# Two-layer graph network on one core: first gather step from raw node features, other order of loads and stores around the stage ends

## The edit

The first step's 1024 rows are gathered from the raw input `x` instead of `node0`, half by half, as soon as the indices are there. TensorE transposes each tile, ScalarE copies it out of PSUM, TensorE multiplies it by W_up, and ScalarE writes the scaled result back into slot 0. The second slot-0 index load moves from `edges0` into `prepare`. The receivers (`dst`) and run starts are loaded right behind the stores of the table rows, ahead of the length block; `vec` no longer waits for the table to be stored. In the last loop of `edges0`, at the last but one slot, the third product of the MLP goes ahead of the sums. At the end of `edges0` all three last `p_tab` blocks are stored first, then the node rows; the block's end no longer waits for the row stores of its first part, whose wait is joined to `last_st`.

```diff
@@ prepare
-        x_t += [w["gx"][:, u].rearrange("p t f -> p (t f)")[:, 0:XT] for u in range(SLOTS)]
+        x_t += [emb[:, 0:XT]] + [w["gx"][:, u].rearrange("p t f -> p (t f)")[:, 0:XT] for u in range(1, SLOTS)]
+        turned = acc[:, at + cols + 6 * TILES:at + cols + 6 * TILES + 4 * P]
...
+        raw_tiles = [w["gx"][:, 0, 4 * c:4 * c + 4, :] for c in range(2)]
+        ps_turn, ps_raw = (ps_m[:, 1, 4 * b:4 * b + 4, :] for b in range(2))
@@ sync
                 load_rows_t(e, by_sync[0])
+                load_idx(0)
                 e.dma_start(length, ...)
...
                 store_rows(5)
                 store_rows(6)
+                e.dma_start(dst_i[:], a["dst"]).then_inc(ld_dst, 16)
+                e.dma_start(start_i, a["start"][:, 0:LTILES // 2].to_broadcast([P, LTILES // 2])).then_inc(ld_dst, 16)
                 e.wait_ge(len_st, 16 * 3)
                 e.dma_start(narrow, dram["length"]).then_inc(ld_len, 16)
-                e.dma_start(dst_i[:], a["dst"]).then_inc(ld_dst, 16)
-                e.dma_start(start_i, a["start"][:, 0:LTILES // 2].to_broadcast([P, LTILES // 2])).then_inc(ld_dst, 16)
-                e.wait_ge(tab_st, 16 * NG)
                 e.dma_start(vec, a["vec"]).then_inc(ld_vec, 16)
...
+                for sem in raw_landed:
+                    e.wait_ge(sem, 16 * 4)
+                e.dma_start(w["idx"][:, 0, :], a["src"].bitcast(u32)[:, SLOTS * TPS:(SLOTS + 1) * TPS])\
+                    .then_inc(w["idx_in"][0], 16)
@@ scalar
+                def turn_out(c):
+                    e.wait_ge(raw_mm, 2 * c + 1)
+                    e.activation(turned, ps_turn.rearrange("p t f -> p (t f)"), ACT.Copy).then_inc(raw_ok, 1)
+
+                def raw_out(c):
+                    e.wait_ge(raw_mm, 2 * c + 2)
+                    e.activation(raw_tiles[c], ps_raw, ACT.Copy, scale=float(MUL) ** -0.5).then_inc(raw_ok, 1)
...
                 for g in range(NG):
                     node_rows(g)
+                for c in range(2):
+                    turn_out(c)
+                    raw_out(c)
                 for s in range(early):
                     square(s)
@@ gpsimd
+                e.wait_ge(w["idx_in"][0], 16)
+                e.sem_inc(gate, 1)
+                for c in range(2):
+                    gather_step(e, w["idx"], a["x"], w["gx"], raw_landed[c:c + 1], 0, range(4 * c, 4 * c + 4))
                 e.wait_ge(tab_st, 16 * NG)
                 e.sem_inc(gate, 1)
-                for u in range(SLOTS - 1):
+                for u in range(1, SLOTS - 1):
@@ tensor
+                def turn(c):
+                    e.wait_ge(raw_landed[c], 16 * 4)
+                    if c == 0:
+                        e.wait_ge(g_own, 8)
+                        e.wait_ge(tab_ok, NG - 1)
+                    for t in range(4):
+                        last = e.transpose(ps_turn[:, t, :], raw_tiles[c][:, t, :], k["ident"][:])
+                    last.then_inc(raw_mm, 1)
+
+                def raw_rows(c):
+                    e.wait_ge(raw_ok, 2 * c + 1)
+                    for t in range(4):
+                        last = e.matmul(ps_raw[:, t, :], turned[:, t * P:(t + 1) * P], w_up[:], start=True, stop=True)
+                    last.then_inc(raw_mm, 1)
+
+                for c in range(2):
+                    turn(c)
+                    raw_rows(c)
                 for s in range(early + 2):
                     widen(s)
@@ edges0, sync
-                def store_end(part, tiles, rows_st):
+                def store_rows(part, tiles):
                     columns = slice(tiles.start * P, tiles.stop * P)
-                    for t in range(tiles.start, tiles.stop):
-                        e.wait_ge(p_even, 2 * UNITS + 1 + t)
-                        e.wait_ge(p_odd, 2 * UNITS + 2 + t)
-                        e.dma_start(p_g[:, NT - END + t, :], v["p_buf_e"][:, t, :]).then_inc(pad_st, 16)
...
-                store_end(0, TWO, pad_st)
-                store_end(1, ONE, k["last_st"])
+                for t in range(END):
+                    e.wait_ge(p_even, 2 * UNITS + 1 + t)
+                    e.wait_ge(p_odd, 2 * UNITS + 2 + t)
+                    e.dma_start(p_g[:, NT - END + t, :], v["p_buf_e"][:, t, :]).then_inc(pad_st, 16)
+                store_rows(0, TWO)
+                store_rows(1, ONE)
...
-                e.wait_ge(pad_st, 16 * (4 + END))
+                e.wait_ge(pad_st, 16 * (2 + END))
@@ edges0, tensor
                         j, h = i * SLOTS + u, u % 2
+                        early_weights = last and u == SLOTS - 2
+                        if early_weights:
+                            e.wait_ge(plain_ok, j + 1)
+                            layer0_third(e, w, mlp, 1 - h, j + 2)
                         e.wait_ge(half_ok, j + 1)
                         e.wait_ge(acc_own, j + 1)
                         sums(h, 0)
-                        e.wait_ge(plain_ok, j + 1)
-                        layer0_third(e, w, mlp, 1 - h, j + 2)
+                        if not early_weights:
+                            e.wait_ge(plain_ok, j + 1)
+                            layer0_third(e, w, mlp, 1 - h, j + 2)
@@ second layer, sync
-                e.wait_ge(k["last_st"], 32)
+                e.wait_ge(k["last_st"], 64)
```

More of the change, by code:

```diff
@@ L365, in prepare @@
         wide_mm, centre_ok = (m.sem(n) for n in ("wide_mm", "centre_ok"))
+        raw_in = m.sem("raw_in")
+        raw_landed = (raw_in, w["landed"][0])
+        raw_mm, raw_ok = (m.sem(n) for n in ("raw_mm", "raw_ok"))
+        raw_tiles = [w["gx"][:, 0, 4 * c:4 * c + 4, :] for c in range(2)]
+        ps_turn, ps_raw = (ps_m[:, 1, 4 * b:4 * b + 4, :] for b in range(2))
         def load_rows_t(e, g, lo=0, hi=XT):
@@ L373, in _, with load_idx @@
             def _(e):
+                def load_idx(u):
+                    e.dma_start(w["idx"][:, u, :], a["src"].bitcast(u32)[:, u * TPS:(u + 1) * TPS])\
+                        .then_inc(w["idx_in"][u], 16)
                 load_rows_t(e, 0, 0, SPLIT)
                 load_rows_t(e, by_sync[0])
+                load_idx(0)
                 e.dma_start(length, a["length"].rearrange("e (q n) -> (e q) n", q=WIDE)).then_inc(ld_len, 16)
@@ L378, in _ @@
                     load_rows_t(e, g)
-                for u in range(SLOTS):
-                    e.dma_start(w["idx"][:, u, :], a["src"].bitcast(u32)[:, u * TPS:(u + 1) * TPS])\
-                        .then_inc(w["idx_in"][u], 16)
+                for u in range(1, SLOTS):
+                    load_idx(u)
                 for name in ("w0", "w1", "w2", "b0", "b1"):
@@ L482, in _ @@
                 e.dma_start(dram["key_row"], key_r).then_inc(row_st, 16)
+                e.wait_ge(raw_ok, 4)
             @block.gpsimd
@@ L760, in __init__, with whole_step @@
         self.cols = [c[:, tiles] for c in whole.cols]
+def whole_step(u):
+    return 16 * (TPS - 4 if u == 0 else TPS)
 def edges0(nc, a, k, dram, w, later, v, mlp, left):
@@ L836, in steps @@
                         if not last and u >= idx_from:
-                            e.wait_ge(landed[u], i * (16 * TPS) + 16 * TPS)
+                            e.wait_ge(landed[u], i * (16 * TPS) + whole_step(u))
                             load_idx(i * SLOTS + (u + SLOTS), u)
@@ L857, in _ @@
                     e.dma_start(emb[:, 1 - h, :], dram["emb"][:, (h + 3) * HALF:(h + 4) * HALF]).then_inc(emb_in[1 - h], 16)
-                for u in range(SLOTS - 2):
-                    early_idx(u)
+                early_idx(1)
                 store_powers(e, dram, k, mlp["emb_st"], 1)
@@ L879, in _ @@
                 store_tables(UNITS - 1)
-                def store_end(part, tiles, rows_st):
+                def store_rows(part, tiles):
                     columns = slice(tiles.start * P, tiles.stop * P)
-                    for t in range(tiles.start, tiles.stop):
-                        e.wait_ge(p_even, 2 * UNITS + 1 + t)
-                        e.wait_ge(p_odd, 2 * UNITS + 2 + t)
-                        e.dma_start(p_g[:, NT - END + t, :], v["p_buf_e"][:, t, :]).then_inc(pad_st, 16)
                     e.wait_ge(x1_ok, UNITS + part + 1)
                     e.dma_start(x1_g[:, NT - END + tiles.start:NT - END + tiles.stop, :], v["x1_e"][:, tiles, :])\
-                        .then_inc(rows_st, 16)
+                        .then_inc(k["last_st"], 16)
                     e.wait_ge(t_ok, UNITS + part + 1)
                     e.dma_start(dram["x1_t"][:, LAST + columns.start:LAST + columns.stop], v["x1_te"][:, columns])\
-                        .then_inc(rows_st, 16)
+                        .then_inc(k["last_st"], 16)
                 flag = left.flag(e, "sync")
-                store_end(0, TWO, pad_st)
-                store_end(1, ONE, k["last_st"])
+                for t in range(END):
[4 more added lines that the diff above has]
+                store_rows(1, ONE)
                 e.wait_ge(later_ld, 16 * N_LATER)
@@ L1424, in run @@
             if name == "sync":
```

(2 more changed lines are left out.)

## The computation

```python
def layer0(node_feats, edge_vec, edge_length, senders, receivers):
    Y1 = SQ3 * edge_vec / (norm(edge_vec) + 1e-12)
    h = silu(radial_embedding(edge_length) @ mlp_w0 + mlp_b0)
    h = silu(h @ mlp_w1 + mlp_b1)
    w = (h @ mlp_w2 + mlp_b2).reshape(-1, 4, MUL)
    s, v = node_feats[:, :MUL], node_feats[:, MUL:].reshape(-1, MUL, 3)
    xs = s @ W_up0 / MUL ** 0.5
    xv = einsum('nmc,mk->nkc', v, W_up1) / MUL ** 0.5
    ss, vv = xs[senders], xv[senders]
    m0, m1 = w[:, 0] * ss, w[:, 1][:, :, None] * ss[:, :, None] * Y1[:, None, :]
    m2, m3 = w[:, 2][:, :, None] * vv, w[:, 3] * (einsum('emc,ec->em', vv, Y1) / SQ3)
    ...   # segment sums by receiver, two output products
def layer1(x, src, dst, edge_type):
    ...   # per edge: MLP by type on [x[src], x[dst]], sigmoid score, sum by dst, then a GRU cell
x = layernorm(x + layer0(x, edge_attr, edge_weight, src, dst))
x = layernorm(x + layer1(x, src, dst, edge_type))
```

## The kernel as it stood

| | |
|---|---|
| time, median of 3 runs | 2168.35 us (2165.23 to 2169.37) |
| the profiled execution | 2169.41 us, span 2167.6 us |
| TensorE matmul / weight load busy | 1771.0 us / 1422.0 us |
| VectorE / ScalarE / GpSimd busy | 1470.1 / 1334.1 / 1594.2 us |
| DMA busy, first four of 40 slices | 8, 5, 2, 2 tenths |
| mean granted TensorE clock | 0.896 of full |
| GpSimd gathers | 831 in each layer |

### Profiler output for the unedited kernel

The page is one execution under the profiler, slowest core; times in us unless marked ns, Lnnn a source line. Parts: engine busy times, 40 slices in busy tenths (PEclk is TensorE's granted clock), DMA queues, the critical chain, the costliest instruction groups (busy, mean ns, idle before and its releaser), DMA issues. The chain is left out here.

```text
span 2167.6 us, 43589 instructions
## 1 busy us (share of the span) xinstructions
PE 1771.0 (82%) x9979; PEld 1422.0 (66%) x9979; DVE 1470.1 (68%) x3716; ACT 1334.1 (62%) x4373; POOL 1594.2 (74%) x1691
## 2 busy tenths in 40 slices
PE   6898999999999999999867876767677666767766
PEld 3676766667667666666647766666666666666656
DVE  6775655555555555556546787777777877877877
ACT  6786877877777777777534555454454544444444
POOL 6777777777777777777657777777777777777773
PEclk7899999999999999999988998887887888887888
DMA  8522332332332332322267855455555455454452
GB/s 294 125 56 64 85 78 75 84 77 76 83 80 74 82 81 73 87 76 77 75 201 202 232 126 121 114 119 115 115 115 120 110 120 116 110 124 109 114 121 52
DMA packets 220620, 236.11 MB, mean 109 GB/s; under 512 B 72860, under 2 KB 162888, under 8 KB 220139
## 3 DMA queue, kind: packets, MB, share of 16 engines
q0 software_dynamic: 53184, 109.45, 22.6%
q1 hardware_dynamic: 79419, 70.25, 10.5%
q10 hardware_dynamic: 87968, 55.87, 10.4%
HBM read 190.83 MB, written 44.57 MB: 109 GB/s over the span
## 5 line engine op out<-in xcount | busy, mean ns | idle before, releaser
L655 POOL DMA_INDIRECT gp<-p_tab_d,idx x831 | 787.7, 948 | 278.4 <-issue 247.2
L655 POOL DMA_INDIRECT gx<-node_d,idx x831 | 795.0, 957 | 266.6 <-issue 261.1
L747 ACT ACTIVATE msg<-ws,y 128x32 f32<-128x32 f32 x2448 | 539.6, 308 | 76.1 <-DVE ws L723 75.6
L1020 PEld LDWEIGHTS ps_a<-hot,msg 128*128 128x128 f32 x3324 | 413.0, 199 | 195.8 <-DVE msg L732 107.5
L2050 PE MATMUL ps_e<-win,hot_x 128*128 128x129 f32 x1664 | 295.9, 350 | 261.0 <-DVE hid L2232 236.5
L1020 PE MATMUL ps_a<-hot,msg 128*128 128x128 f32 x3324 | 436.0, 287 | 62.2 <-DVE msg L732 51.0
L2050 PEld LDWEIGHTS ps_e<-win,hot_x 128*128 128x128 f32 x1664 | 271.1, 255 | 283.5 <-DVE hid L2232 242.3
L726 DVE TENSOR_TENSOR vy<-gx,y 128x768 f32<-128x768 f32 (+1 forms) x105 | 99.7, 950 | 324.0 <-DMA gx<-node_d,idx 323.6
L1935 ACT ACTIVATE hid<-hid,score 128x128 f32<-128x128 f32 x832 | 277.5, 393 | 10.1
L2232 DVE TENSOR_TENSOR hid<-ps_e,gp 128x387 f32<-128x387 f32 (+1 forms) x312 | 142.1, 509 | 140.2 <-DMA gp<-p_tab_d,idx 131.9
L705 PE MATMUL ps_w<-w,h 128*128 128x256 f32 x832 | 223.5, 415 | 0.0
(11 more groups left out here) (292 smaller groups left out, 2153.4 us busy)
## 6 DMA issues: line engine op xcount, KB each, us to landing
win<-q_tab_d ACTq DMA_DIRECT2D x408, 64.5 KB
key_row<-key_row_d ACTq DMA_DIRECT2D x100, 256.0 KB, 3.9
gx<-node_d,idx POOLq DMA_INDIRECT x831, 2.8
gp<-p_tab_d,idx POOLq DMA_INDIRECT x831
p_tab_d<-acc SPq DMA_DIRECT2D x23, 516.0 KB
q_tab_d<-unit_area SPq DMA_DIRECT2D x36, 258.0 KB
q_tab_d<-acc SPq DMA_DIRECT2D x5, 774.0 KB, 5.3
emb<-emb_d SPq DMA_DIRECT2D x102, 32.0 KB
```

Of the source, the lines that this page charges most:

```text
L655: e.indirect_dma_start(out=buf[:, h, t, :], out_offset=None, in_=table, in_offset=bass.IndirectOffsetOnAxis(ap=idx[:, h, t:t + 1], axis=0) ...
L747: last = e.activation(self.cols[1][:, tile, c, :], self.ws[:, tile, :], ACT.Copy, scale=y[:, c:c + 1])
L1020: last = e.matmul(ps_a[:, h, b, :], msgs[h].tile(t, b), hot[:, h, t, :], start=t == tiles.start, stop=t == tiles.stop - 1)
```

## Timing with the edit

Run time stayed within half a per cent, up by 0.16%.

The changed kernel takes 2172.20 us in the median of 30 runs (2169.03 to 2175.10), the kernel before 2168.35 in 31 runs: a ratio of 1.0016, with a 95% interval of 1.0011 to 1.0022. It is slower by about 3.8 us. Its profiled execution took 2174.32 us, with a span of 2172.5. One of the 11 runs of a later kernel, the one with the raw gather undone, took 2301.46 us at a granted clock of 0.72 and is left out of that kernel's median.

The account below looks back on a forecast made before the run. The prediction took GpSimd, which issues the gathers, as the bound where the change acts. Its terms summed as 2168.35 + 0.3 (start) - 4.9 (hand-over) = 2163.7 us, range 2159.5 to 2168.0.

Parts of the forecast that it names:

- GpSimd's head start: First stage: raw gathers fit into GpSimd's 13.68 us wait, taking about 10 us from its 24 gathers; the rest becomes idle.
- The net of the first stage: Start of the kernel up to the first gather behind the barrier: gains and losses together cost +0.3 us.
- 1.2 us gained: First-stage barrier: slot 3's gather can begin at about 57.2 instead of about 58.4.
- The landing of the length block: First stage: the block queues behind receivers, starts and raw gathers on full DMA engines, landing 1 to 3 us later.
- The added matmuls: First stage, TensorE: the extra matmuls may keep its clock up and return about 1 us.
- The route named as the strongest one to a slower kernel: Length block 5 us later, all reaching the gathers; hand-over gains only 1.9 us: 2171.5 us; chance of slower overall 0.10.
- The end of the first layer: Hand-over to the second layer: GpSimd starts it at 1093.3 instead of 1098.21, 4.9 us less.
- the early product: Hand-over: last step's weights run while TensorE is idle, removing VectorE's 3.92 us wait; the tail moves up 3.9 us.
- The reordered stores: Hand-over: last table block issued when ready gains 1.9 us; row stores occupying SyncE before the barrier give back about 0.9.
- the second layer carries everything to the end: Second layer: bound by gathers alike, it carries the hand-over's 4.9 us gain to the kernel's end.

Follow-up runs that it names:

- the first stage's change alone: Changed kernel with early third product and reordered table-block stores undone, keeping raw gather, its transform and receivers ahead of the length block: 2174.91 us, ratio 1.0017 to the kernel before.
- the end parts alone: Kernel before plus only the early third product in the last loop and the last table blocks stored ahead of the node rows: 2165.50 us, ratio 0.9990.

## Looking back

### Why the prediction was wrong

The forecast was 2163.7 us, 4.7 faster; measured were 2172.20, 3.85 slower. The main cause of the measured outcome is that the first stage ends 8 to 10 us later (at 66.65 and 65.22 us in two executions, where it was 56.92), and the first layer's gathers behind its barrier start that much later: at 67.38 instead of 58.38. From the last gather of the first layer to the first of the second the same trace is 4.5 us shorter (6.3 in the other). With the two changes at the end of the first layer alone (the last third product earlier, the table blocks stored first) the kernel took 2165.5 us, 0.10% faster than before (0.01 to 0.19%); with the first stage's change alone it was 0.17% slower (0.08 to 0.26%), about as much as with both.

**That GpSimd's head start becomes idle time: right.** The prediction said that the 10 us taken from GpSimd's list would be lost, because slot 3 is gathered only behind the stage's barrier. GpSimd stood idle for 18.81 us in front of it. Even with the raw rows' transposes and products moved behind the first embedding work and the receivers loaded behind the length block again, the raw gather gained nothing: 2168.32 us, where the kernel without anything of the first stage's change took 2165.50.

**The net of the first stage, forecast as +0.3 us: the term that failed; it is +9.0 in the trace.** Its parts as forecast, 1.2 us gained, 1 to 3 lost and 1 returned, give -1.2 to +0.8. What went wrong in them:

- The landing of the length block, from which the widening matmuls start the embedding work, was put at 1 to 3 us later. It landed at 33.1 instead of 28.2, 4.9 later (31.8 in the other execution). Both parts of the change share this: with only the receivers' loads ahead of it the block landed at 30.8, with only the raw gather at 30.4, each some 3 us behind the 27.7 of the kernel that has neither. The receivers lengthen its transfer (9.4 us from issue to landing instead of 6.5 to 6.9); with the raw gather alone the transfer takes 7.1, and the block is issued later, at 23.3 instead of 20.8 to 21.7.
- The wait of TensorE was not in the sum at all. The diff puts the transposes and products of the raw rows ahead of the widening matmuls. The second half of the raw rows could be used only at 34.25 us, and transforming it lasted until 38.05, while the length block lay there from 33.1: 5.0 us more. With the transform behind the embedding work the first widening ran at 32.12 and the stage ended at 62.72 instead of 66.65. By the Trainium skill, page PSUM — Partial Sum Buffer, section Engine vs sequencer instructions, matmuls start and complete in program order. The trace agrees: no widening matmul ran between 33.1 and 38.05. It takes both parts of the change: with the receivers behind the length block again the second half was in use at 26.68, and its transform was over when the block came.
- The added matmuls were to hold TensorE's clock up and return about 1 us. They did not: from 22 to 28 us the granted clock is 0.50 in the changed kernel, the lower level of 1.2 GHz (0.54 before), and a widening matmul takes 0.60 us in both.

From the first widening matmul to the stage's end it is 28.6 us after and 28.7 before, so all of the 9.8 us by which the embedding work starts later reaches the barrier. Only 0.7 us come back: GpSimd starts 0.73 us behind the stage's end, where before it was still busy with its own list and started 1.46 behind. In time neither cost shows by itself: with the transform moved back the kernel took 2170.83 us (ratio to the kernel before 1.0015), with the order of the loads put back 2170.26 (1.0014), with both put back 2168.32 (1.0005), where the changed kernel has 1.0016, and the intervals of neighbours overlap.

The route named as the strongest one to a slower kernel was a length block 5 us later whose delay all reaches the gathers. That half came true (4.9 us), but TensorE's wait was not in it either. It was priced with 5 us for the start where 9 came, and with a gain of 1.9 for the end where 4.5 came; so its 2171.5 is close to the measured time, but by two errors that cancel.

**The end of the first layer, forecast as 4.9 us less: right for the early product, not shown for the stores, and near in size in the traces.** The time from the last gather of the first layer to the first of the second fell from 26.3 us to 21.8 and 19.95. The early third product takes away a wait of VectorE of 3.9 us, which three traces with the old order show, and none of seven with the new one. The prediction had the reason in part. TensorE was indeed idle there, for 3.8 us; but its granted clock had also fallen to 0.50, and the sums and products behind the idle time took 8.5 us, where the same work took 4.5 a step earlier at a clock of 1.00. With the products in that place the clock stays at 1.00 and they take 1.99 us instead of 3.78. The reordered stores were forecast at 1.9 less 0.9; alone, they made no measurable difference (0.9998, 0.9989 to 1.0007). In time, the two parts together are worth 2.2 us (0.2 to 4.1), less than the 3.8 to 6.3 of the traces. And not all of the 4.5 is theirs: with the first stage's change alone, and the end as before, that stretch was already 2.2 us shorter (24.1). Of the 1.9 us between the two traces of the changed kernel, 1.5 are a low clock in one of them.

**That the second layer carries everything to the end: right.** From its first gather to the end it took 1069.4 us before and 1069.3 and 1069.0 after.

Open is how the pieces of the traces add up to the times. For the changed kernel they do: the 4.9 us between the spans are the 3.85 of the medians and 1.1 us by which the two traced executions lie differently above them. For the first stage's change alone they do not quite: its start is 8.9 us later and its hand-over 2.2 shorter, 6.7 us together, and its time is longer by 1.7 to 5.6. Its traced execution was the longest of its 11. Why the hand-over shortens there, with nothing changed in it, is open. The start of the kernel before, 56.92 us, comes from one execution; two kernels with the same first stage showed 55.98 and 56.71. The times of the changed kernel fall into two groups, 12 runs up to 2170.8 us and 18 from 2172.0, and both traced executions are of the upper one or near it (2174.32 and 2171.54), so in the shorter ones the stage may end sooner; no trace shows it. How much of the wait for the second raw half is the DMA engines and how much the gather's own descriptors was not separated.

### What to carry to other kernels

Work that is moved to an earlier place on an in-order engine must have its data there before the data of what stands behind it; compare the two landings first. A load put ahead of another on full DMA engines can cost it more than its size: here 636 KB of receivers and starts lengthened the next load's transfer by 2.5 to 2.9 us, where by estimate 636 KB at the 423 GB/s seen in this stage are 1.5 us. A free engine gains nothing if a barrier keeps it from the next piece of work: look first for what ends last at the barrier, here the chain from one load, and load that first. Where a wait is long, read the granted clock around it: here the work behind TensorE's idle time ran at half the clock, and with a product moved into the idle time it ran at full clock. A reordered tail can be a gain and still vanish in the total, so time the parts of a change one by one.

### What the hardware showed that was not expected

While the length block, 624 KB onto 48 partitions, is under way, the DMA engines are busy but move little. Windows of the kernel before, with the granted clock, the DMA share and the GB/s as the last three columns:

```profile
24.00:26.00 2.00, 0.00 (x0) 0.00 (x0) 0.00 (x0) 0.00 (x0) 1.12 (x1) 0.50 0.98 158
26.00:28.00 2.00, 0.00 (x0) 0.00 (x0) 0.00 (x0) 0.00 (x0) 1.39 (x3) 0.50 0.83 187
28.00:30.00 2.00, 1.75 (x4) 0.38 (x4) 0.15 (x1) 1.05 (x2) 1.48 (x2) 0.50 1.09 423
```

The block landed at 28.2. Up to then the DMA engines are 83 to 98% busy and move 158 to 187 GB/s; in the two microseconds behind it they move 423. With the end parts alone, where it landed at 27.7, it is 147 and 98 GB/s from 23 to 27 us and 380 from 27 to 29. Other loads were under way in the same time (receivers, starts, directions), so that the block itself is the reason is not shown. The raw half that is gathered in the same stretch takes long: in the changed kernel it was in use 11.4 us behind its last issue (9.9 in the second trace, 11.3 with the first stage's change alone), the first half 6.0. With the receivers' loads behind the length block again it was 4.9 us, in use at 26.68. By the Trainium skill, page DMA: Bandwidth & Descriptors, section Queues, rings and completion order, each DMA engine takes turns between its queues packet by packet. From that alone one would not expect a gather to wait for a whole load of another queue, and 9.9 to 11.4 us are long beside 4.9; but no run here shows the order in which one DMA engine served the packets.

In the kernel before, a low TensorE clock followed idle time and cost as much again. TensorE was idle for 3.78 us up to 1068.40; the granted clock was 1.00 up to 1066 us, 0.73 from 1066 to 1068 and 0.50 from 1068 to 1076, and 1.00 again from 1078. The sums and products that began at 1068.40 took 8.5 us, where those of the step before took 4.5 at 1.00. Why the clock falls where it does, these runs don't show: in one trace of the changed kernel it fell to 0.50 between 1088 and 1090 us, in the other it stayed at 1.00 over the same work.
